# Two half-filled products of an expert's gate and up, placed on the two halves of TensorE's array

## The chip, the cores and the metric

The kernel runs on one core of a Trainium2 chip. The metric is the time of one execution on the device in microseconds (us), the median of several. The core has five engines that run their own instruction streams and meet through semaphores: TensorE (PE in the profile, with its weight loads as PEld), VectorE (DVE), ScalarE (ACT), GpSimd (POOL) and SyncE (SP), which only starts transfers.

## The reference, cut to what matters

A small language model of one layer: an embedding with rounded weights, attention by distances, and a mixture of 16 experts with a shared one. The last part is the one that the change touches. Each expert takes its 2048 best-scored tokens (`capacity`), of 192 numbers each, and has 768 hidden units.

```python
n = b * l
x = hidden_states.reshape(n, d)                      # 16384 x 192
scores = jax.nn.sigmoid(x @ gate_weight.T)
capacity = math.ceil(n / E * TOP_K)                  # 2048
topk_score, topk_ids = jax.lax.top_k(scores.T, capacity)
xg = x[topk_ids]
gate = jax.nn.silu(jnp.einsum('ecd,efd->ecf', xg, Wg))
up = jnp.einsum('ecd,efd->ecf', xg, Wu)
out = jnp.einsum('ecf,edf->ecd', gate * up, Wd)
out = out * topk_score[..., None]
y = jnp.zeros((n, d), x.dtype).at[topk_ids.reshape(-1)].add(out.reshape(-1, d))
```

## The kernel before

**Stages.** The program runs one stage behind another: constants and weight stacks, embedding and projections, attention, scores, the shared expert, the choice of tokens, and the experts, which take the time from about 1700 us to the end. In the experts stage a block is 512 tokens (`BLOCK`, four tiles of 128) of one expert; there are 16 experts of four blocks, 64 blocks in all. A block's hidden units are done in six slices of 128 (`f` from 0 to 5), so there are 384 slices.

**Numbers as two halves.** Float32 values are kept as a high and a low part in float16. A token has 192 numbers, so it fills one and a half rows of the 128 partitions. `CHUNKS` lists the five products that make up one gate or up slice, as pairs of a weight chunk and a token chunk. Weight chunk 0 is the high part of numbers 0 to 127; chunk 1 is the high part of numbers 128 to 191, twice, on partitions 0 to 63 and 64 to 127; chunks 2 and 3 are the same of the low part. Token chunk 0 is the high part of numbers 0 to 127, chunk 1 holds the high part of numbers 128 to 191 on partitions 0 to 63 and their low part on 64 to 127, chunk 2 is the low part of numbers 0 to 127. In the fourth product, (3, 1), the upper 64 partitions multiply a low part by a low part.

**The order on TensorE.** It is written out by hand in `step` of `experts`. Each slice is `gate_up` (line 980: five products into the bank `g_ps`, five into `u_ps`, each 128 x 128 weights on 512 token columns), then perhaps a job for the next expert's weights or token ids, then `down` of the slice before (12 products of 192 columns into `y_ps`), then perhaps another job. In slice 3 `turn` (line 972) transposes the next block's token rows into chunks (`c_ps`), 12 transposes of 128 columns, and ScalarE's `keep_chunks` (line 1009) copies them to memory, two blocks in turn. The jobs are the transposes of gate's and up's weights (line 1853, eight), those of the down weights (line 1859, four, of 128 and 64 partitions by turns) and some products for the token ids.

**Who waits for whom.** ScalarE's `activate` reads `g_ps` into `silu`, VectorE's `hidden` multiplies it by `u_ps` into `h_ps`; ScalarE then writes `h_hi`, VectorE `rest` writes `h_lo`, and `down` reads both. `gate_up` waits for `silu_done` of the slice before ahead of its first product (the bank `g_ps` must have been read) and for `h_done` ahead of up's first (the same for `u_ps`).

Of the kernel before, what the change touches and what calls it, by code (L numbers as in the profile page):

```python
# [22 lines left out]
F16 = mybir.dt.float16  # L23
# [3 lines left out]
P = 128  # L27
D = 192
REST = D - P
# [5 lines left out]
SPLIT = 64.0  # L35

CHUNKS = ((0, 0), (1, 1), (2, 0), (3, 1), (0, 2))
EPS = 1e-5
QMAX = 127.0
ROUND = 1.5 * 2.0 ** 23  # L40
# [4 lines left out]
class At:  # L45


    def __init__(self, turn, period, c):
        self.turn, self.period, self.c = turn, period, c
# [20 lines left out]
def run_steps(eng, n, lead, lag, period, step):  # L70

    low = -(-(lag + 3) // period) * period
    high = max((n - lead) // period * period, 0)
    if high - low < 2 * period:
        low = high = n
    for i in range(-lead, low):
        step(At(0, period, i))
    if high > low:
        with eng.Fori(low // period, high // period) as turn:
            for c in range(period):  # L80
                step(At(turn, period, c))
    for i in range(high, n + lag):
        step(At(0, period, i))


def need(eng, sem, value, apart=None):

    if not isinstance(value, int) or value > 0:  # L90
        eng.wait_ge(sem, value)
        if apart is not None and not isinstance(value, int):
            eng.sem_inc(apart, 1)
# [41 lines left out]
def make_constants(nc, top, ws_dram, x_dram, dims):  # L135
# [10 lines left out]
    with Mem(nc, "const") as m:  # L146
# [7 lines left out]
        @block.sync  # L154
        def _(sp):
            sp.dma_start(rows[:], x_dram).then_inc(loaded, 16)
            sp.dma_start(k["ws"][:], ws_dram.to_broadcast([P, 1])).then_inc(loaded, 16)
# [11 lines left out]
        def _(dve):  # L169
            nc.vector.memset(k["eps"][:], EPS)  # L170
            dve.wait_ge(loaded, 32)
# [92 lines left out]
def embed_and_project(nc, k, dims, emb, wqkv, stack_dram, v_dram, h_dram):  # L264
# [6 lines left out]
    with Mem(nc, "emb") as m:  # L271
# [164 lines left out]
        def _(act):  # L436
# [52 lines left out]
            def step(i):  # L489
                deviations(i.back(1))  # L490
                keep_queries(i.back(4))
                keep_values(i.back(4))
                split(i.back(1))
                keep_chunks(i.back(2))
                keep_squares(i.back(5))
# [4 lines left out]
        def _(pe):  # L500
            pe.wait_ge(set_up, 2)

            def step(i):
# [10 lines left out]
                if t.live(NB):  # L514
# [3 lines left out]
                    for half, n in ((0, P), (1, REST)):  # L518
                        for c, (w, x) in enumerate(CHUNKS):
                            last = pe.matmul(q_ps[a][0:n, half, :], wqkv[:, w, half * P:half * P + n], chunks[:, a, x, :],  # L520
                                             start=c == 0, stop=c == len(CHUNKS) - 1)
                    last.then_inc(q_mm, 1)
                    need(pe, v_done, t.times(1, -1))
                    for s in range(STEPS):
                        for c, (w, x) in enumerate(CHUNKS):
                            last = pe.matmul(v_ps[a][:, s, :], chunks[:, a, x, s * P:(s + 1) * P], wqkv[:, w, D:2 * D],
                                             start=c == 0, stop=c == len(CHUNKS) - 1)
                    last.then_inc(v_mm, 1)
# [45 lines left out]
def attention(nc, k, dims, w_out, b_out, mv, stack_dram, v_dram, h_dram, h1_dram):  # L574
# [17 lines left out]
    with Mem(nc, "att") as m:  # L592
# [116 lines left out]
        def _(pe):  # L709
# [64 lines left out]
            def project(r):  # L774
                if r.live(NB):
# [5 lines left out]
                    for s in range(STEPS):  # L781
                        for c, (w, x) in enumerate(CHUNKS):
                            pe.matmul(x_ps[:, s * D:(s + 1) * D], chunks[:, x, s * P:(s + 1) * P], w_out[:, w, :],
# [117 lines left out]
        def _(act):  # L901
# [30 lines left out]
            def step(i):  # L932
                bulk(i, 0)
                keep_chunks(i.back(post))
                keep_out(i.back(out))
                bulk(i, 1)
# [5 lines left out]
BLOCK = TILES * P  # L942


class FeedForward:
# [6 lines left out]
    def __init__(self, nc, m, nf, y_done, turns=True):  # L952

        self.nc, self.nf, self.y_done = nc, nf, y_done
        self.silu = m.sb("silu", [P, 2, BLOCK], F32)
        self.h_hi = m.sb("h_hi", [P, 3, BLOCK], F16)
        self.h_lo = m.sb("h_lo", [P, 3, BLOCK], F16)
        if turns:
            self.chunks = m.sb("chunks", [P, 2, 3, BLOCK], F16)
            self.c_ps = m.ps("c_ps", [P, 4, BLOCK], F16)  # L960
        self.g_ps, self.u_ps, self.h_ps = m.bank("g_ps"), m.bank("u_ps"), m.bank("h_ps")
        self.y_ps = m.ps("y_ps", [P, 2, 512], F32)
        (self.turned, self.chunks_done, self.g_mm, self.u_mm, self.silu_done, self.h_done, self.hi_done,
         self.lo_done, self.down_mm) = (m.sem(x) for x in (
             "turned", "chunks_done", "g_mm", "u_mm", "silu_done", "h_done", "hi_done", "lo_done", "down_mm"))
# [5 lines left out]
    def turn(self, pe, b, n, rows, eye):  # L971

        if b.live(n):
            need(pe, self.chunks_done, b.times(1, 0))
            for t in range(TILES):
                for c in range(3):
                    last = pe.transpose(self.c_ps[:, c, t * P:(t + 1) * P], rows(b, t)[:, c * P:(c + 1) * P], eye[:])  # L977
            last.then_inc(self.turned, 1)

    def gate_up(self, pe, b, n, f, wg, wu, chunks):  # L980

        if not b.live(n):
            return
        nf = self.nf
        need(pe, self.silu_done, b.times(nf, f))
        for ps, w, done in ((self.g_ps, wg, self.g_mm), (self.u_ps, wu, self.u_mm)):
            if ps is self.u_ps:
                need(pe, self.h_done, b.times(nf, f))
            for c, (s, x) in enumerate(CHUNKS):
                last = pe.matmul(ps[:], w[:, s, f * P:(f + 1) * P], chunks[:, x, :],  # L990
                                 start=c == 0, stop=c == len(CHUNKS) - 1)
            last.then_inc(done, 1)

    def down(self, pe, b, n, f, wd):

# [15 lines left out]
    def keep_chunks(self, act, b, n):  # L1011
        if b.live(n):
            act.wait_ge(self.turned, b.times(1, 1))
            need(act, self.u_mm, b.times(self.nf, -self.nf))
            self.nc.scalar.copy(self.chunks[:, b.slot(2)], self.c_ps[:, 0:3, :]).then_inc(self.chunks_done, 1)

    def activate(self, act, b, n, f):
        if not b.live(n):
# [948 lines left out]
```

## Time and profile before

| | |
|---|---|
| median of 3 runs | 3052.99 us (3052.63 to 3055.32) |
| span of the profiled execution | 3052.3 us |
| TensorE busy, whole span | 2724.6 us (89%) |
| VectorE, ScalarE, GpSimd busy | 2143.7, 1652.7, 1089.2 us |
| experts, from 1700 us on: TensorE busy | 1320.24 of 1352.00 us |

The span is the time from the first to the last instruction of one profiled execution; the runs are timed without the profiler, and their median lies 0.7 us above the span. In the rows a matmul is named by its line, its output tile and its inputs. A form such as 64*128 is the part of the array that it uses, rows by columns, and 128x512 its output. A row that merges several instructions gives the start of the first and the time to the end of the last; since matmuls overlap in the records, the time that one takes in a dense stream is read from start to start. "PEclk" is the clock granted to TensorE as a share of full speed.

### The profile page before, as it was taken

Reading aid. Unit: us, or ns where it says so; the run is one execution under the profiler, and the core shown is the slowest. Engines: PE = TensorE matmul, PEld = TensorE weight load, DVE = VectorE, ACT = ScalarE, POOL = GpSimd, SP = SyncE. Lnnn points to the kernel's source line nnn. Section 1 sums busy time; section 2 is a strip of 40 time slices with the busy share of each in tenths; the row PEclk is TensorE's granted clock in tenths of the full one; section 3 lists DMA queues with packets and bytes.
Section 4 is the critical chain, followed back from the end, with each engine's and each line's share of the span. In section 5 each row is a group of like instructions: output and inputs, shape, how many; then the busy total and the mean of one; then the engine's idle time right before and its main releaser. Section 6 shows DMA issues by size and latency. Waiting matters only on the chain. (4 is left out here: it accounts for less than half of the span.)

```text
span 3052.3 us, 72517 instructions
## 1 busy us (share of the span) xinstructions
PE 2724.6 (89%) x24856; PEld 1767.0 (58%) x24856; DVE 2143.7 (70%) x5245; ACT 1652.7 (54%) x2266; POOL 1089.2 (36%) x1326
## 2 busy tenths in 40 slices
PE   4888699888988855899957999999999999999997
PEld 2555256565665645566634666666666666666664
DVE  5887789888988756688855666566666656666653
ACT  3777599888988934333323444444444444444443
POOL 4777111111111134000003544545554455445553
PEclk9999699999999975899977999999999999999999
DMA  3666565555455359322312333322332233223322
GB/s 92 186 190 182 126 130 134 123 121 132 127 121 125 85 164 320 112 79 84 86 56 51 63 60 64 62 47 52 65 63 60 59 66 60 38 61 62 64 43 22
DMA packets 249044, 292.64 MB, mean 96 GB/s; under 512 B 45472, under 2 KB 222896, under 8 KB 248752
## 3 DMA queue, kind: packets, MB, share of 16 engines
q1 hardware_dynamic: 193456, 223.61, 26.2%
q0 software_dynamic: 55296, 65.05, 12.6%
q8 instruction: 193, 3.16, 0.4%
q14 instruction: 99, 0.81, 0.1%
HBM read 172.68 MB, written 103.28 MB: 90 GB/s over the span
## 5 line engine op out<-in xcount | busy, mean ns | idle before, releaser
L1036 DVE SCALAR_TENSOR_TENSOR experts_h_ps<-experts_u_ps,experts_silu 128x512 f32<-128x512 f32 x384 | 268.1, 698 | 357.7 <-PE experts_u_ps L990 325.5
L1026 ACT CAST experts_h_hi<-experts_h_ps 128x512 f16<-128x512 f32 x384 | 224.7, 585 | 503.9 <-DVE experts_h_ps L1036 493.9
L990 PE MATMUL experts_g_ps<-experts_chunks,experts_wg 128*128 128x512 f16 x1920 | 481.2, 381 | 14.3 <-issue 12.7
L990 PE MATMUL experts_u_ps<-experts_chunks,experts_wu 128*128 128x512 f16 x1920 | 482.1, 382 | 0.0
L1699 POOL DMA_INDIRECT out<-experts_y,experts_ids x256 | 407.5, 1592 | 193.5 <-DVE experts_y L1817 125.4
L830 DVE TENSOR_SCALAR att_dist<-att_d_ps 128x384 f32<-128x384 f32 x768 | 389.4, 546 | 84.0 <-PE att_d_ps L719 50.4
L1005 PE MATMUL experts_y_ps<-experts_wd,experts_h_hi 128*128 128x192 f16 x3072 | 413.0, 247 | 1.2 <-DVE experts_h_lo L1044 1.2
L1005 PE MATMUL experts_y_ps<-experts_wd,experts_h_lo 128*128 128x192 f16 x1536 | 378.2, 246 | 0.0
L1023 ACT ACTIVATE experts_silu<-experts_g_ps 128x512 f32<-128x512 f32 x384 | 229.1, 597 | 267.3 <-PE experts_g_ps L990 267.3
L1044 DVE TENSOR_TENSOR experts_h_lo<-experts_h_ps,experts_h_hi 128x512 f16<-128x512 f32 x384 | 264.1, 688 | 115.5 <-ACT experts_h_hi L1026 115.0
L1679 POOL DMA_INDIRECT experts_rows<-packs,experts_ids x256 | 253.6, 990 | 219.8 <-issue 148.8
L990 PEld LDWEIGHTS experts_u_ps<-experts_chunks,experts_wu 128*128 128x128 f16 x1920 | 189.1, 98 | 230.2 <-issue 6.4
L1005 PEld LDWEIGHTS experts_y_ps<-experts_wd,experts_h_hi 128*128 128x128 f16 x3072 | 273.1, 98 | 57.6 <-DVE experts_h_lo L1044 6.1
L718 PE MATMUL att_d_ps<-att_moving,att_fixed 128*128 128x256 f16 x768 | 215.6, 299 | 69.7 <-DMA att_fixed<-stack 25.8
L990 PEld LDWEIGHTS experts_g_ps<-experts_chunks,experts_wg 128*128 128x128 f16 x1920 | 179.9, 98 | 161.5 <-issue 19.1
L915 ACT ACTIVATE att_dist<-att_dist 128x4608 f32<-128x4608 f32 x64 | 257.5, 4048 | 25.4 <-DVE att_dist L830 25.3
L645 POOL CAST att_pack<-att_att 128x384 f16<-128x384 f32 x64 | 32.2, 502 | 657.8 <-DVE att_att L847 657.8
L918 ACT ACTIVATE att_dist<-att_dist 128x4608 f32<-128x4608 f32 x64 | 257.2, 4049 | 0.2
L718 PEld LDWEIGHTS att_d_ps<-att_moving,att_fixed 128*128 128x128 f16 x768 | 76.7, 100 | 178.8 <-DVE att_dist L830 97.8
L719 PE MATMUL att_d_ps<-att_moving,att_fixed 128*128 128x128 f16 x768 | 174.2, 235 | 0.0
L1688 POOL COPY experts_parts<-experts_parts 128x128 f16<-128x128 f16 x192 | 51.7, 297 | 326.7 <-DVE experts_parts_d L1753 326.1
L326 POOL DMA_INDIRECT emb_row<-in_L_tok_weight,emb_picked x128 | 125.3, 979 | 71.7 <-POOL emb_picked L323 48.5
(235 smaller groups left out, 5337.5 us busy)
## 6 DMA issues: line engine op xcount, KB each, us to landing
att_moving<-stack SPq DMA_DIRECT2D x128, 192.0 KB
att_fixed<-stack SPq DMA_DIRECT2D x256, 96.0 KB
values<-emb_vals SPq DMA_DIRECT2D x64, 204.0 KB
att_vals<-values SPq DMA_DIRECT2D x64, 204.0 KB
h<-emb_h SPq DMA_DIRECT2D x64, 192.0 KB
att_hb<-h SPq DMA_DIRECT2D x64, 192.0 KB
h<-att_h SPq DMA_DIRECT2D x64, 192.0 KB
gates_h<-h SPq DMA_DIRECT2D x32, 384.0 KB, 3.9
```

Source lines behind the costliest of these rows:

```text
L718: pe.matmul(d_ps[h % 3][:, 0:SEQ], fixed[:, a, h, 0:P], moving[:, a, h, :], start=True, stop=True)
L830: nc.vector.tensor_scalar(dist[i.slot(R)][:, h, :], d_ps[h % 3][:, 0:W], 0.0, None, ALU.min).then_inc(clamped, 1)
L915: nc.scalar.activation(whole, whole, ACT.Sqrt, scale=-2.0).then_inc(rooted, 1)
L918: nc.scalar.activation(whole, whole, ACT.Exp, scale=-float(HD) ** -0.5).then_inc(exped, 1)
L990: last = pe.matmul(ps[:], w[:, s, f * P:(f + 1) * P], chunks[:, x, :], start=c == 0, stop=c == len(CHUNKS) - 1)
L1005: last = pe.matmul(self.y_tile(t), h[:, f % 3, cols], wd[:, f, part, :], start=f == 0 and c == 0 and t % 2 == 0, stop=f == self.nf - 1 and ...
L1023: self.nc.scalar.activation(self.silu[:, s], self.g_ps[:], ACT.Silu, scale=1.0 / SPLIT).then_inc(self.silu_done, 1)
L1026: self.nc.scalar.copy(self.h_hi[:, f % 3], self.h_ps[:]).then_inc(self.hi_done, 1)
L1036: self.nc.vector.scalar_tensor_tensor(out=self.h_ps[:], in0=self.u_ps[:], scalar=1.0 / SPLIT, in1=self.silu[:, s], op0=ALU.mult, op1=ALU.m ...
L1044: self.nc.vector.tensor_tensor(self.h_lo[:, f % 3], self.h_ps[:], self.h_hi[:, f % 3], ALU.subtract).then_inc(self.lo_done, 1)
L1679: nc.gpsimd.indirect_dma_start(out=rows[:, a, s, :], out_offset=None, in_=pack_dram, in_offset=bass.IndirectOffsetOnAxis(ap=ids[:, t.slot( ...
L1699: nc.gpsimd.indirect_dma_start(out=out_dram, in_=y[:, a, s, :], in_offset=None, compute_op=ALU.add, out_offset=bass.IndirectOffsetOnAxis(a ...
```

## The change

`gate_up` now has a second form for the experts. Gate's and up's fourth products shrink to the 64 partitions that matter: gate's uses weights and tokens on partitions 0 to 63, up's those on 64 to 127. They are issued one behind the other, after gate's four whole products and ahead of up's four, into their two banks. Up's half needs the tokens' high part of numbers 128 to 191 on partitions 64 to 127, which no chunk had; `turn` makes a fourth chunk for it, numbers 64 to 191 of the high part, by four more transposes, and the copy of the chunks is a third longer. The wait for `h_done` now stands ahead of the pair. The shared expert keeps the old form.

```diff
+PAIRED = ((0, 0), (1, 1), (2, 0), (0, 2))
...
+        self.whole = CHUNKS
         if turns:
-            self.chunks = m.sb("chunks", [P, 2, 3, BLOCK], F16)
+            self.whole = PAIRED
+            self.chunks = m.sb("chunks", [P, 2, 4, BLOCK], F16)
...
-                for c in range(3):
-                    last = pe.transpose(self.c_ps[:, c, t * P:(t + 1) * P], rows(b, t)[:, c * P:(c + 1) * P], eye[:])
+                for c, at in enumerate((0, P, 2 * P, REST)):
+                    last = pe.transpose(self.c_ps[:, c, t * P:(t + 1) * P], rows(b, t)[:, at:at + P], eye[:])
...
+        for c, (s, x) in enumerate(PAIRED):
+            pe.matmul(self.g_ps[:], wg[:, s, cols], chunks[:, x, :], start=c == 0, stop=False)
+
+        need(pe, self.h_done, b.times(nf, f))
+        pe.matmul(self.g_ps[:], wg[0:REST, 3, cols], chunks[0:REST, 1, :], start=False, stop=True).then_inc(self.g_mm, 1)
+        pe.matmul(self.u_ps[:], wu[REST:P, 3, cols], chunks[REST:P, 3, :], start=True, stop=False)
+        for c, (s, x) in enumerate(PAIRED):
+            last = pe.matmul(self.u_ps[:], wu[:, s, cols], chunks[:, x, :], start=False, stop=c == len(PAIRED) - 1)
+        last.then_inc(self.u_mm, 1)
...
-            self.nc.scalar.copy(self.chunks[:, b.slot(2)], self.c_ps[:, 0:3, :]).then_inc(self.chunks_done, 1)
+            self.nc.scalar.copy(self.chunks[:, b.slot(2)], self.c_ps[:]).then_inc(self.chunks_done, 1)
```

On TensorE a slice and the down products behind it stood like this in the experts stage before (output tiles and sizes, `g_ps` gate, `u_ps` up, `y_ps` down):

```order
L990 MATMUL experts_g_ps<-experts_chunks,experts_wg 128x512 x5
L990 MATMUL experts_u_ps<-experts_chunks,experts_wu 128x512 x5
L1005 MATMUL experts_y_ps<-experts_wd,experts_h_hi 128x192 x2
L1005 MATMUL experts_y_ps<-experts_wd,experts_h_lo 128x192
L1005 MATMUL experts_y_ps<-experts_wd,experts_h_hi 128x192 x2
L1005 MATMUL experts_y_ps<-experts_wd,experts_h_lo 128x192
```

The same place in the changed kernel, with one product of 512 columns for each half of the array in the middle, followed a few rows on by the transposes of `turn` and the next slice:

```order
L1001 MATMUL experts_g_ps<-experts_chunks,experts_wg 128x512 x4
L1004 MATMUL experts_g_ps<-experts_chunks,experts_wg 128x512
L1005 MATMUL experts_u_ps<-experts_chunks,experts_wu 128x512
L1007 MATMUL experts_u_ps<-experts_chunks,experts_wu 128x512 x4
L1021 MATMUL experts_y_ps<-experts_wd,experts_h_hi 128x192 x2
```

The number of products is the same, ten; the fourth of gate moved to the end of gate's, that of up to the front of up's, so that both are neighbours. In `turn` (the token rows into `c_ps`), with the job behind it, the row counts 12 before:

```order
L977 MATMUL experts_c_ps<-top_eye16,experts_rows 128x128 x12
L1867 MATMUL experts_shared<-experts_own,experts_reach 128x512
```

and 16 now:

```order
L980 MATMUL experts_c_ps<-top_eye,experts_rows 128x128 x16
L1883 MATMUL experts_shared<-experts_own,experts_reach 128x512
```

Nothing else moved on TensorE; the four further transposes stand in the same place, in slice 3.

## Rows read from the trace of the kernel before

**Rows 1.** The page, its first part: busy time, share, instructions

```profile
PE 2724.6 (89%) x24856; PEld 1767.0 (58%) x24856; DVE 2143.7 (70%) x5245; ACT 1652.7 (54%) x2266; POOL 1089.2 (36%) x1326
```

**Rows 2.** Windows, core 0: busy us and instructions of each engine, clock, DMA

```profile
1700.00:3052.00 1352.00, 1320.24 (x10349) 846.55 (x10346) 847.52 (x1781) 580.99 (x1050) 675.62 (x655) 0.99 0.30 56
```

**Rows 3.** Waits of TensorE from 1700 us on: total, times, longest

```profile
PE experts_g_ps L990 <- issue: 12.7, 5, 2.8
PE experts_y_ps L1005 <- DVE experts_h_lo L1044: 1.2, 1, 1.2
```

**Rows 4.** Timeline of TensorE, a plain slice: start us, us, work

```profile
2340.96 1.24 PE L990 MATMUL experts_g_ps<-experts_chunks,experts_wg 128*128 128x512 f16 x5
2342.03 1.24 PE L990 MATMUL experts_u_ps<-experts_chunks,experts_wu 128*128 128x512 f16 x5
2343.11 0.33 PE L1005 MATMUL experts_y_ps<-experts_wd,experts_h_hi 128*128 128x192 f16 x2
...
2344.10 1.24 PE L990 MATMUL experts_g_ps<-experts_chunks,experts_wg 128*128 128x512 f16 x5
```

**Rows 5.** The page, its costliest groups: busy us, mean ns, idle before

```profile
L1026 ACT CAST experts_h_hi<-experts_h_ps 128x512 f16<-128x512 f32 x384 | 224.7, 585 | 503.9 <-DVE experts_h_ps L1036 493.9
L990 PE MATMUL experts_g_ps<-experts_chunks,experts_wg 128*128 128x512 f16 x1920 | 481.2, 381 | 14.3 <-issue 12.7
```

**Rows 6.** Timeline, TensorE and its loads, around the down weights' transposes

```profile
2305.14 0.65 PE L1859 MATMUL experts_shared<-top_eye,experts_parts_d 128*128 128x128 f16 x4
...
2305.29 0.39 PEld L1859 LDWEIGHTS experts_shared<-top_eye,experts_parts_d 64*128 64x128 f16 x3 [0.26 <-issue]
...
2305.72 0.34 PE L1005 MATMUL experts_y_ps<-experts_wd,experts_h_hi 128*128 128x192 f16 x2
```

**Rows 7.** Timeline of TensorE, transposes in one shape

```profile
2301.55 0.61 PE L1853 MATMUL experts_shared<-top_eye,experts_parts 128*128 128x128 f16 x8
2301.99 0.33 PE L1005 MATMUL experts_y_ps<-experts_wd,experts_h_hi 128*128 128x192 f16 x2
...
2333.99 0.83 PE L977 MATMUL experts_c_ps<-top_eye,experts_rows 128*128 128x128 f16 x12
2334.66 1.03 PE L990 MATMUL experts_g_ps<-experts_chunks,experts_wg 128*128 128x512 f16 x4
```

**Rows 8.** Timeline of TensorE in the embedding, from 158 and from 158.72 us

```profile
158.01 1.37 PE L520 MATMUL emb_q_ps<-emb_chunks,first_wqkv 128*128 128x256 f16 x10
...
158.65 0.73 PE L520 MATMUL emb_q_ps<-emb_chunks,first_wqkv 128*64 128x256 f16 x5
...
159.31 0.92 PE L526 MATMUL emb_v_ps<-first_wqkv,emb_chunks 128*128 128x192 f16 x9
```

**Rows 9.** Timeline of TensorE in the attention, four column tiles

```profile
602.83 0.64 PE L742 MATMUL att_o_ps<-att_dist,att_vals 128*32 128x256 f32 x8
603.29 0.40 PE L746 MATMUL att_o_ps<-att_e,att_vals 128*32 128x128 f32 x8
603.51 0.40 PE L750 MATMUL att_o_ps<-att_dist,att_vals 128*32 128x128 f32 x8
```

**Rows 10.** Timeline of TensorE, products of one column with whole weight loads

```profile
2379.86 0.17 PE L1873 MATMUL experts_shared<-experts_hundred,experts_past 128*128 128x1 f16 x1
2379.89 0.16 PE L1874 MATMUL experts_shared<-experts_one,experts_earlier 128*128 128x1 f16 x1
```

**Rows 11.** Timeline, the copy of the chunks and the work behind it

```profile
2334.86 1.44 ACT L1015 COPY experts_chunks<-experts_c_ps 128x1536 f16<-128x1536 f16 x1 [0.29 <-PE experts_c_ps L977]
...
2337.07 0.70 DVE L1036 SCALAR_TENSOR_TENSOR experts_h_ps<-experts_u_ps,experts_silu 128x512 f32<-128x512 f32 x1 [1.78 <-PE experts_u_ps L990]
...
2337.81 1.24 PE L990 MATMUL experts_g_ps<-experts_chunks,experts_wg 128*128 128x512 f16 x5
```

**Rows 12.** Timeline, a block in which VectorE prepares ids

```profile
2347.50 0.69 DVE L1036 SCALAR_TENSOR_TENSOR experts_h_ps<-experts_u_ps,experts_silu 128x512 f32<-128x512 f32 x1
...
2347.70 1.24 PE L990 MATMUL experts_g_ps<-experts_chunks,experts_wg 128*128 128x512 f16 x5
```

More of the change, by code:

```diff
@@ L985, in gate_up @@
         need(pe, self.silu_done, b.times(nf, f))
[L986 to L992, printed above, removed]
+        cols = slice(f * P, (f + 1) * P)
+        if self.whole is CHUNKS:
+            for ps, w, done in ((self.g_ps, wg, self.g_mm), (self.u_ps, wu, self.u_mm)):
+                if ps is self.u_ps:
+                    need(pe, self.h_done, b.times(nf, f))
+                for c, (s, x) in enumerate(CHUNKS):
+                    last = pe.matmul(ps[:], w[:, s, cols], chunks[:, x, :],
+                                     start=c == 0, stop=c == len(CHUNKS) - 1)
+                last.then_inc(done, 1)
+            return
+        for c, (s, x) in enumerate(PAIRED):
+            pe.matmul(self.g_ps[:], wg[:, s, cols], chunks[:, x, :], start=c == 0, stop=False)
+        need(pe, self.h_done, b.times(nf, f))
+        pe.matmul(self.g_ps[:], wg[0:REST, 3, cols], chunks[0:REST, 1, :], start=False, stop=True).then_inc(self.g_mm, 1)
[3 more added lines that the diff above has]
+        last.then_inc(self.u_mm, 1)
     def down(self, pe, b, n, f, wd):
```

## The prediction, made before the changed kernel ran

> **What bounds the kernel now.** I read the busy shares first, then the windows, the waits, and last the start times in the timeline. The span is 3052.3 us and TensorE has the largest share, 2724.6 us [rows 1]. The change touches only the expert stage, so what matters is that stage's own balance: from 1700 to 3052 us TensorE is busy for 1320.24 of 1352.00 us at a granted clock of 0.99, VectorE for 847.52, ScalarE for 580.99 [rows 2]. Of the 32 us without a matmul the waits give 12.7 us to five stops with no releaser and 1.2 us to one wait for `experts_h_lo` [rows 3]; the rest are pieces too short for that view. So each nanosecond that TensorE's stream gains or loses in this stage is a nanosecond of the kernel, as long as the other engines still arrive in time.
>
> A busy share says nothing here about how tight the stream is, since the matmul records overlap (five products of 512 columns are a row of 1.24 us, but the next row starts 1.07 or 1.08 us after it). I therefore read start against start. One slice without extra work runs gate 2340.96, up 2342.03, down 2343.11, next gate 2344.10 [rows 4]: 3.14 us, of which gate and up take 1.075 us each, or 0.215 to 0.216 us for each product of 512 columns. That is a dense stream: nothing but columns. A product of 64 partitions costs the same there as one of 128, since the fourth ones cannot be told from the rest.
>
> **What the change removes.** Of two fourth products in a slice, one is laid beside the other. There are 1920 products in each of gate and up, five a slice, so 384 slices [rows 5]. The stage now issues as many products as before; only their place in the array and their order are different. If the pair costs what one product costs, a slice loses 0.216 us, and 384 slices 82.9 us.
>
> **What it adds in each slice.** Both products of the pair use 64 rows of the array where the products before and behind use 128. The question that decides the case is what TensorE pays for going into that shape and out again. The kernel before has such places. The transposes of the down weights (L1859) alternate between 128 and 64 rows, four to a job. They start at 2305.14 and the next work starts at 2305.72 [rows 6]. Transposes that keep one shape take 0.055 us each: eight from 2301.55 to 2301.99 [rows 7]. Two of 128 columns and two of 64 should take 0.11 and 0.055 us, 0.165 us together; they take 0.58. The 0.415 us belongs to two trips into the 64-row shape and out again, 0.21 us a trip. The weight loads show where: the first 64-row load starts 0.26 us after the load engine went idle, at 2305.29, which is 0.15 us after the transpose ahead of it started and not 0.055 us [rows 6]. In the stream it would have been issued ahead, beneath the running product. [...]
>
> Narrower columns tell the same. In the embedding, five products of 256 columns in full shape start at 158.01, five in the 128*64 shape at 158.65, the next full ones at 159.31 [rows 8]. At 0.108 us each (half of 0.215) five are 0.54 us, so going in costs 0.10 and coming out with what follows 0.12 us. [...] The length of the product ahead (64 or 128 columns in one case, 256 in the other) makes no visible difference. Going in is 0.15 - 0.055 = 0.095 in the one and 0.10 in the other. [...]
>
> [...]
>
> Do the two halves run beside each other? No row of before has two row halves. The nearest has four column tiles: eight float32 pieces of 256 columns (four tiles, two passes) start at 602.83, eight of 128 columns at 603.29, the next eight at 603.51 [rows 9]. Eight of 256 columns in a row would need 0.86 us even at the 16-bit price; these take 0.46. Twice the 0.22 of the 128-column ones is 0.44, and the 0.02 us over that is 0.007 us for each of the three further tiles. So different tiles of one shape overlap, with that offset. The upper end for the offset is about 0.03 us, the spacing at which products with a full weight load of 128 columns each follow one another (2379.86, 2379.89) [rows 10]; the lower end is zero. I take 0.007, because it is from the only rows with different tiles.
>
> [...]
>
> A slice: two products now 0.432 us; the pair 0.216 + 0.007 + 0.195 = 0.418 us. Gain 0.014 us, times 384 is 5.4 us.
>
> **What it adds in each block.** The fourth token chunk needs four more transposes in `turn`, in each of the 64 blocks (384 slices by six). Twelve start at 2333.99 and the gate behind them at 2334.66 [rows 7], 0.056 us each. 4 x 64 x 0.056 = 14.3 us, all in the same dense stream. Nothing hides them.
>
> ScalarE's copy of the chunks grows from 1536 to 2048 columns. It takes 1.44 us now and a cast of 512 columns 585 ns [rows 5, 11], so 0.83 ns for each further column: 0.43 us, after which `silu` of slice 4 starts. In the block shown the copy starts at 2334.86 and ends at 2336.30, and `h_ps` runs from 2337.07 to 2337.77 [rows 11]. If all of the 0.43 us came through, `h_ps` would end at 2338.20. TensorE wants it ahead of the next slice's pair, 2337.81 plus four products, 2338.67. Near 0.5 us is left, so I price it at nothing; without that cover it would be 64 x 0.43 = 27.5 us.
>
> **The wait that moves.** `h_done` of the slice before is now waited for after four gate products, not five, 0.22 us earlier, with the pair, up's four products and the down product queued behind it. The tightest row is a block in which VectorE prepares ids: `h_ps` runs 2347.50 to 2348.19, and gate starts at 2347.70 [rows 12], up 1.08 us later. The new point is 2347.70 + 0.86 = 2348.56, still 0.37 us after it. Gate's last product ends 0.1 us later than before, up's 0.014 us earlier, and `h_ps` waits for up: nothing moves there.
>
> **Sum.** -5.4 + 14.3 = +8.9 us on the span of 3052.3, which is 0.7 us under the median of 3052.99 us. Forecast 3062 us. From the ends: round trip 0.19 and no offset gives 0.026 us a slice, -10 + 14.3 = +4.3 us, 3057 us; round trip 0.22 and offset 0.03 gives a loss of 0.034, +13.1 + 14.3 = +27.4 us, 3080 us.
>
> **Rivals.** (a) The shape changes are free for products as long as these, because 512 columns give time to load ahead. Then 0.216 - 0.007 = 0.209 us a slice, 80.3 us, less 14.3: -66 us, 2987 us. It would be the pairing at its full worth. For it: no row has a change behind 512 columns. Against it: the price is the same behind 64, 128 and 256 columns, and 256 columns are already longer than the price itself. It decides as soon as a trip costs under 0.17 us (0.209 less 14.3/384), where the kernel is no slower. 5 in 100. [...]
> (b) A trip at the cheap end, 0.19 us or a little under: 3055 to 3059 us, no change that can be told. For it: it lies at the edge of what starts rounded to 0.01 us allow in [rows 6]; against it: both places, [rows 6, 8], read 0.20 or more. 22 in 100.
> (c) The halves do not overlap: 0.216 - 0.007 more a slice, +80.3 us, 3142 us. For it: row halves both write all 128 partitions of PSUM in one stretch, which the four column tiles don't; against it: they write different banks. 7 in 100.
> (d) ScalarE's longer copy takes the place of TensorE as the bound around slices 4 and 5: up to 27.5 us more, 3089 us. Against it the 0.5 us of margin. 4 in 100.
> The forecast itself: 62 in 100.
>
> **Numbers.** A measurement of this kernel tells about 0.2%, 6 us, from no change. Faster is (a) and a rest: 0.06. Same is (b) and the near edge of the forecast, 0.24. Slower is the rest, 0.70. The range leaves out (a), (c) and (d) and spans the bounds of the forecast and of (b): 3055 to 3079.
>
> **What the trace after would show.** Gate's four products, then about 0.1 us in which the load engine is idle, two 64*128 loads close together, two matmuls within 0.01 us of one another, 0.1 us more ahead of up's first full load; a plain slice of 3.13 us, start to start, against 3.14; sixteen transposes in 0.89 us; a copy of 1.87 us; waits of TensorE for `h_ps` still near zero. The forecast is wrong if the second half starts 0.2 us behind the first, if a full load stands beneath the pair, or if the plain slice is under 3.08 or over 3.18 us.

## The result, and the profile after

The changed kernel takes 3066.25 us (median of 6 runs, 3061.06 to 3070.24) against 3054.15 us for the kernel before on the same chips (6 runs, 3052.42 to 3058.30). The ratio is 1.0038, with a 95% interval of 1.0027 to 1.0050: 11.6 us slower (8 to 15). The prediction was 3062 us, 8.9 us slower.

The page of the profiled execution, its span and the busy times:

```profile
span 3063.8 us, 73029 instructions
...
PE 2729.3 (89%) x25112; PEld 1703.9 (56%) x25112; DVE 2144.3 (70%) x5245; ACT 1681.2 (55%) x2266; POOL 1086.7 (35%) x1326
```

The span grew by 11.5 us; TensorE is busy for 4.7 us more (11.7 more in the experts, less ahead of them), its weight loads for 63 us less. That last number is no gain: the loads overlap the matmuls either way (in the experts stage 1320.24 us of matmuls and 846.55 of loads in 1352.00 us before [rows 2], 1331.94 and 791.91 in 1364.00 us after). The windows row of the experts stage (columns as in [rows 2]):

```profile
1700.00:3064.00 1364.00, 1331.94 (x10574) 791.91 (x10572) 847.76 (x1779) 607.49 (x1050) 671.96 (x655) 0.99 0.31 56
```

TensorE is still busy for all but 32 us of the stage, as in [rows 2]. ScalarE's 27 us more are the longer copies. The waits of TensorE in this stage, the rows that answer to [rows 3]:

```profile
PE experts_g_ps L1001 <- issue: 12.6, 5, 2.8
PE experts_y_ps L1021 <- DVE experts_h_lo L1060: 1.2, 1, 1.2
```

They are the same to 0.1 us. So nothing was turned into a wait of TensorE on another engine: the loss lies inside the stream. (The load engine's own waits name `h_ps` ahead of gate's half 12 times, 5.1 us in all. That is 0.42 us each, which is also what its row shows ahead of a pair where it waits for nothing, further down; no time was added there.) The timeline of TensorE around one slice and the `turn` behind it (start, us, work), against [rows 4] and [rows 7]:

```profile
2310.84 1.03 PE L1001 MATMUL experts_g_ps<-experts_chunks,experts_wg 128*128 128x512 f16 x4
2311.80 0.39 PE L1004 MATMUL experts_g_ps<-experts_chunks,experts_wg 64*128 64x512 f16 x1
2311.80 0.39 PE L1005 MATMUL experts_u_ps<-experts_chunks,experts_wu 64*128 64x512 f16 x1
2312.12 1.04 PE L1007 MATMUL experts_u_ps<-experts_chunks,experts_wu 128*128 128x512 f16 x4
...
2312.99 0.33 PE L1021 MATMUL experts_y_ps<-experts_wd,experts_h_hi 128*128 128x192 f16 x2
...
2313.98 1.06 PE L980 MATMUL experts_c_ps<-top_eye,experts_rows 128*128 128x128 f16 x16
2314.88 1.03 PE L1001 MATMUL experts_g_ps<-experts_chunks,experts_wg 128*128 128x512 f16 x4
```

Read start against start. Four gate products take 0.96 us; three of them are 0.647, which leaves 0.313 for the fourth and the way into the 64-row shape: 0.097 over a plain 0.216. The two halves start together (2311.80 both). From the pair to up's first whole product it is 0.32 us: 0.216, and 0.10 over it. Up's four take 0.87 us and not 0.863. The slice ends, with its down products, at 2313.98, 3.14 us after it began, exactly what the slice of [rows 4] took. The time of one product has been saved and nothing is won. Behind it sixteen transposes take 0.90 us where twelve took 0.67 [rows 7].

The weight loads of such a pair (the bracket is the idle time of the load engine before):

```profile
2301.32 0.09 PEld L1004 LDWEIGHTS experts_g_ps<-experts_chunks,experts_wg 64*128 64x128 f16 x1 [0.42 <-issue]
2301.33 0.09 PEld L1005 LDWEIGHTS experts_u_ps<-experts_chunks,experts_wu 64*128 64x128 f16 x1
2301.64 0.55 PEld L1007 LDWEIGHTS experts_u_ps<-experts_chunks,experts_wu 128*128 128x128 f16 x4 [0.23 <-issue]
```

Both half loads are issued within 0.01 us, but only 0.42 us after the load engine's last work, and the next whole load again 0.23 us after theirs. [rows 6] showed such a gap, of 0.26 us, at the down weights' job. In the slice shown above the load of the first down product, behind whole products, runs ahead: it starts at 2312.78, 0.21 us before its product. Gate's half load starts at 2311.79, 0.01 us or less before its product, and up's first whole load at 2312.11, likewise.

The copy of the chunks (shortest, median and longest duration in ns):

```profile
L1031 ACT COPY experts_chunks<-experts_c_ps x64: 1865/1865/1866, 1633.7 to 3019.1; 128x2048 f16<-128x2048 f16 x64
```

The chunk transposes also measure the stage block by block. The same two transposes four blocks apart (one expert) start, in the kernel before and in the changed one, at:

```profile
2375.83 0.83 PE L977 MATMUL experts_c_ps<-top_eye,experts_rows 128*128 128x128 f16 x12
...
2462.19 0.83 PE L977 MATMUL experts_c_ps<-top_eye,experts_rows 128*128 128x128 f16 x12
```

```profile
2380.62 1.06 PE L980 MATMUL experts_c_ps<-top_eye,experts_rows 128*128 128x128 f16 x16
...
2467.79 1.06 PE L980 MATMUL experts_c_ps<-top_eye,experts_rows 128*128 128x128 f16 x16
```

86.36 and 87.17 us: 0.203 us a block, 13.0 us over 64. I use this reading for single microseconds below, because the sum over the stage also holds five stops of TensorE of 2 to 3 us (12.7 us in [rows 3]), and what they cost differs from run to run. Each stop stands in a block of its own. Behind some stops the granted clock falls for a stretch, to 0.51 of full speed in the first row below; behind others it stays, at 1.00 in the second. These are two stretches of the kernel before, a microsecond or two behind its second and its third stop (columns as in [rows 2]; the number behind POOL's is the clock):

```profile
2144.60:2148.00 3.40, 3.40 (x15) 1.91 (x14) 0.91 (x3) 0.69 (x2) 0.52 (x2) 0.51 0.40 109
2322.00:2325.50 3.50, 3.50 (x26) 2.11 (x24) 2.38 (x6) 1.50 (x3) 0.52 (x2) 1.00 0.55 154
```

In the kernel before, the block with a stop is 2.5 us longer than its like where the clock stayed, and 4.3 to 4.6 us where it fell, which it did behind four stops of the five: 20.3 us in all. In the changed kernel it fell behind four too, for 20.9 us in all. Why TensorE stops there, and what decides whether the clock falls, the runs don't show.

The stages ahead of the experts move as well. The first and the last chunk transpose start at 1634.1 and 3007.2 us before and at 1631.8 and 3018.8 us after: in the two profiled executions the experts cost 13.9 us more, and 2.3 us of it was given back ahead of them, by chance as far as the traces show.

### The profile page after: what moved, and what is told of

It reads as the page before. It is cut to its first block and busy times, and to the rows that moved or that the text cites. A ratio compares the mean times of both kernels' runs of the same rounds, so it can differ in the third digit from the quotient of the medians.

```text
span 3063.8 us, 73029 instructions
## 1 busy us (share of the span) xinstructions
PE 2729.3 (89%) x25112; PEld 1703.9 (56%) x25112; DVE 2144.3 (70%) x5245; ACT 1681.2 (55%) x2266; POOL 1086.7 (35%) x1326
## 5 line engine op out<-in xcount | busy, mean ns | idle before, releaser
L1001 PE MATMUL experts_g_ps<-experts_chunks,experts_wg 128*128 128x512 f16 x1536 | 398.5, 382 | 14.6 <-issue 12.6
L1007 PE MATMUL experts_u_ps<-experts_chunks,experts_wu 128*128 128x512 f16 x1536 | 401.8, 384 | 0.0
L1007 PEld LDWEIGHTS experts_u_ps<-experts_chunks,experts_wu 128*128 128x128 f16 x1536 | 119.4, 98 | 180.3 <-issue 90.4
L1001 PEld LDWEIGHTS experts_g_ps<-experts_chunks,experts_wg 128*128 128x128 f16 x1536 | 142.5, 98 | 116.4 <-issue 19.0
L1021 PEld LDWEIGHTS experts_y_ps<-experts_wd,experts_h_lo 128*128 128x128 f16 x1536 | 150.5, 98 | 0.1
```

The lines of the kernel that those rows point to most:

```text
L1001: pe.matmul(self.g_ps[:], wg[:, s, cols], chunks[:, x, :], start=c == 0, stop=False)
L1007: last = pe.matmul(self.u_ps[:], wu[:, s, cols], chunks[:, x, :], start=False, stop=c == len(PAIRED) - 1)
L1021: last = pe.matmul(self.y_tile(t), h[:, f % 3, cols], wd[:, f, part, :], start=f == 0 and c == 0 and t % 2 == 0, stop=f == self.nf - 1 and ...
```

## The experiments

The first five of the ten runs take a part of the change or its price by itself; the others use what they showed. Times of the kernel before are those of the same chips. Each run was also read like the two fences above, over four blocks with no stop between them; a stage has sixteen such stretches, one for each expert. The down weights' job is in fifteen of them only, as the last expert turns no weights for a next one, so the runs that edit this job are counted times fifteen for it.

| run | four blocks, us | against before, in the stage | by the medians of the runs |
|---|---|---|---|
| before | 86.36 | | |
| changed kernel | 87.17 | +13.0 | +12.1 |
| chunk without the pair | 87.25 | +14.2 | +9.6 |
| pair without the chunk | 86.27 | -1.4 | -1.9 |
| both halves on the same rows | 91.37 | +80.2 | +78.5 |
| one trip, nothing paired | 91.37 | +80.2 | +79.0 |
| two pairs in one trip | 92.34 | +95.7 | +91.8 |
| down job grouped | 85.10 | -18.9 | -21.3 |
| down job padded | 84.17 | -32.9 | -43.0 |
| changed kernel, down job padded | 84.98 | -19.9 | -24.3 |
| down job padded, float32 | 84.01 | -35.3 | -39.7 |
| down job padded, embedding's queries whole | 84.17 | -32.9 | -41.9 |

**The chunk without the pair.** Both fourth products whole again, in the places of the changed kernel:

```diff
-        pe.matmul(self.g_ps[:], wg[0:REST, 3, cols], chunks[0:REST, 1, :], start=False, stop=True).then_inc(self.g_mm, 1)
-        pe.matmul(self.u_ps[:], wu[REST:P, 3, cols], chunks[REST:P, 3, :], start=True, stop=False)
+        pe.matmul(self.g_ps[:], wg[:, 3, cols], chunks[:, 1, :], start=False, stop=True).then_inc(self.g_mm, 1)
+        pe.matmul(self.u_ps[:], wu[:, 3, cols], chunks[:, 1, :], start=True, stop=False)
```

> The changed kernel with both fourth products whole again, in the same places: no shape changes, but the fourth token chunk is made and copied. Theory (TensorE's stream alone sets the stage): four transposes of 0.056 us in 64 blocks, +14.2 us on the kernel before, and the longer copy costs nothing. Rival (ScalarE's copy or the moved wait is on the path too): more than 16 us over before, up to 14 + 27.

Measured: 3062.83 us against 3053.24, ratio 1.0030 (1.0017 to 1.0043), 5 to 13 us slower. That is a little under the 14.2 expected. Its timeline, the chunk transposes four blocks apart:

```profile
2381.02 1.06 PE L980 MATMUL experts_c_ps<-top_eye,experts_rows 128*128 128x128 f16 x16
...
2468.27 1.06 PE L980 MATMUL experts_c_ps<-top_eye,experts_rows 128*128 128x128 f16 x16
```

87.25 us, 0.222 us a block over before, which is four transposes of 0.056 us and no more, 14.2 us over 64 blocks. The blocks show the term at full size; the runs, with their stops, show it at 9.6 with an interval that ends just short of it. In this run's profiled execution the clock fell behind two of the five stops, where before it fell behind four, and the stops cost 15.7 us in place of 20.3: 4.6 us, the size of what is missing from 14.2. That the timed runs differ from before for the same reason is likely and not shown. The rival, that the copy or the moved wait costs on top, is out: nothing exceeds the transposes.

**The pair without the chunk.** 12 transposes and the short copy as before; up's half takes what lies on partitions 64 to 127 of chunk 1, the low part of the tokens in place of the high one:

```diff
-                for c, at in enumerate((0, P, 2 * P, REST)):
+                for c, at in enumerate((0, P, 2 * P)):
...
-        pe.matmul(self.u_ps[:], wu[REST:P, 3, cols], chunks[REST:P, 3, :], start=True, stop=False)
+        pe.matmul(self.u_ps[:], wu[REST:P, 3, cols], chunks[REST:P, 1, :], start=True, stop=False)
```

> The changed kernel without the fourth chunk: up's half reads partitions 64 to 127 of chunk 1, so it multiplies other data. 12 transposes a block as before. Theory (read from the starts of the changed kernel's trace: 0.096 in, 0.003 between the halves, 0.103 out, 0.011 lost behind it): a slice is 0.0025 us shorter than before, -1 us in all. Rival (the prediction's sizes, 0.195 for both ways and 0.007): -5.4 us. Rival (something beside the stream costs): slower than before.

Measured: 3051.30 us against 3053.24, ratio 0.9993 (0.9984 to 1.0002): no difference that can be told. The interval, -4.9 to +0.6 us, holds the -1 of the theory and not the -5.4 of the prediction's sizes, by little. The blocks say it more clearly:

```profile
2375.87 0.83 PE L980 MATMUL experts_c_ps<-top_eye,experts_rows 128*128 128x128 f16 x12
...
2462.14 0.83 PE L980 MATMUL experts_c_ps<-top_eye,experts_rows 128*128 128x128 f16 x12
```

86.27 against 86.36 us: 0.022 us a block, 1.4 us over 64, where the prediction's sizes ask for 5.4. This run and the one before it add up to the changed kernel (-1.4 + 14.2 = 12.8 against 13.0).

**Both halves on the same rows.** As the run before, but up's half uses partitions 0 to 63 too, the same half of the array as gate's:

```diff
-        pe.matmul(self.u_ps[:], wu[REST:P, 3, cols], chunks[REST:P, 1, :], start=True, stop=False)
+        pe.matmul(self.u_ps[:], wu[0:REST, 3, cols], chunks[0:REST, 1, :], start=True, stop=False)
```

> As the run without the fourth chunk, but both half products use partitions 0 to 63, so they can't lie beside each other; the trip into the 64-row shape and out stays. Theory (the two halves overlap wholly in the changed kernel): 0.216 - 0.003 = 0.213 us a slice more than the run without the fourth chunk, +82 us, so about +81 over before. Rival (the halves hardly gain from being on two halves): about the same as that run.

Measured: 3131.70 us against 3053.24, ratio 1.0257 (1.0243 to 1.0271), +78 us; against the run without the chunk, +80 (82 expected). The timeline of a slice:

```profile
2299.76 1.03 PE L1001 MATMUL experts_g_ps<-experts_chunks,experts_wg 128*128 128x512 f16 x4
2300.72 0.39 PE L1004 MATMUL experts_g_ps<-experts_chunks,experts_wg 64*128 64x512 f16 x1
2300.95 0.38 PE L1005 MATMUL experts_u_ps<-experts_chunks,experts_wu 64*128 64x512 f16 x1
2301.26 1.04 PE L1007 MATMUL experts_u_ps<-experts_chunks,experts_wu 128*128 128x512 f16 x4
2302.13 0.28 PE L1869 MATMUL experts_shared<-top_eye,experts_parts 128*128 128x128 f16 x2
```

The second half now starts 0.23 us behind the first, not with it. Over four blocks the run is 5.10 us longer than the one before, 0.2125 us for each of 24 slices. So in the changed kernel the two halves do overlap wholly, and that is worth all it was meant to be.

**One trip, nothing paired.** The kernel before; only gate's fourth product uses 64 partitions:

```diff
+                rows = REST if s == 3 and ps is self.g_ps and self.nf == 6 else P
-                last = pe.matmul(ps[:], w[:, s, f * P:(f + 1) * P], chunks[:, x, :],
+                last = pe.matmul(ps[:], w[0:rows, s, f * P:(f + 1) * P], chunks[0:rows, x, :],
```

> The kernel before with one edit: gate's fourth product uses 64 partitions, the fifth behind it is whole as all others. One trip into the 64-row shape and out in each slice, with a product of 512 columns on either side, and nothing saved. Theory: 0.096 + 0.103 + 0.011 = 0.210 us, times 384, +80.6 us. The prediction's price: 0.195 x 384 = +74.9 us. Rival (a change is free between products of 512 columns): 0.

Measured: 3132.26 us against 3053.24, ratio 1.0265 (1.0251 to 1.0279), +79 us by the medians, 81 by the ratio. By the four blocks it is 5.01 us over 24 slices, 0.209 us each. The timeline of a slice:

```profile
2305.40 1.45 PE L991 MATMUL experts_g_ps<-experts_chunks,experts_wg 128*128 128x512 f16 x5
2306.69 1.24 PE L991 MATMUL experts_u_ps<-experts_chunks,experts_wu 128*128 128x512 f16 x5
2307.76 0.33 PE L1006 MATMUL experts_y_ps<-experts_wd,experts_h_hi 128*128 128x192 f16 x2
```

Gate takes 1.29 us where five plain products take 1.07 or 1.08 [rows 4]; up behind it takes 1.07 as ever. The rival that a change of shape is free between products of 512 columns is dead. A trip costs 0.21 us, and a product costs 0.216. That is why the pair earns nothing; the loss of the changed kernel is then the four transposes.

**Two pairs in one trip.** The changed kernel with the pair issued twice (both fourth products are added twice):

```diff
+        pe.matmul(self.g_ps[:], wg[0:REST, 3, cols], chunks[0:REST, 1, :], start=False, stop=False)
+        pe.matmul(self.u_ps[:], wu[REST:P, 3, cols], chunks[REST:P, 3, :], start=True, stop=False)
         pe.matmul(self.g_ps[:], wg[0:REST, 3, cols], chunks[0:REST, 1, :], start=False, stop=True).then_inc(self.g_mm, 1)
-        pe.matmul(self.u_ps[:], wu[REST:P, 3, cols], chunks[REST:P, 3, :], start=True, stop=False)
+        pe.matmul(self.u_ps[:], wu[REST:P, 3, cols], chunks[REST:P, 3, :], start=False, stop=False)
```

> The changed kernel with the pair issued twice, one behind the other, so both fourth products are added twice. It prices a further pair inside a trip that is paid already. Theory (the way in and out is paid once a trip, whatever stands in it): 0.216 + 0.003 to 0.226 us a slice over the changed kernel, +83 to +87 us, 3150 us. Rival (the loss belongs to each pair): 0.42 us a slice, +161 us.

Measured: 3146.18 us against 3054.41, ratio 1.0301 (1.0284 to 1.0318). Less the changed kernel's 1.0038 that is 80 us, half of what the rival asks. By the four blocks it is 5.17 us over 24 slices, 0.215 us each or 82.7 us in all, at the lower end of the 83 to 87 expected. Its timeline:

```profile
2302.58 0.39 PE L1005 MATMUL experts_u_ps<-experts_chunks,experts_wu 64*128 64x512 f16 x1
2302.80 0.38 PE L1006 MATMUL experts_g_ps<-experts_chunks,experts_wg 64*128 64x512 f16 x1
2302.80 0.38 PE L1007 MATMUL experts_u_ps<-experts_chunks,experts_wu 64*128 64x512 f16 x1
2303.11 1.04 PE L1009 MATMUL experts_u_ps<-experts_chunks,experts_wu 128*128 128x512 f16 x4
```

The second pair comes 0.22 us behind the first, and up's whole products 0.31 us behind that pair, while in the changed kernel they came 0.32 us behind the only one. This difference places the missing hundredths: the first product after a change of shape takes 0.01 us longer than one in the middle of a stretch. A trip is therefore, as an estimate from these starts, about 0.096 us in, 0.01 for the first product inside, 0.09 out and 0.01 for the first product outside, 0.21 us together. For the last term the timelines to 0.01 us are weak alone (0.87 against 0.863 us for up's four); it is also what the one-trip run leaves, 0.209 less the other three.

**The trips that were there already.** If a trip costs 0.2 us wherever TensorE bounds, the kernel before has some to give: the down weights' job makes two [rows 6]. First the order alone:

```diff
-                    for part in range(2):
-                        for half, rows_n in halves:
+                    for half, rows_n in halves:
+                        for part in range(2):
```

> The kernel before with one edit: in the job that turns the down weights, the two transposes of 128 partitions come first and the two of 64 behind them, instead of by turns. One trip a job in place of two, in 96 jobs, about 86 of them inside the dense stream. Theory (each trip into the 64-row shape and out costs about 0.2 us wherever it stands): -0.2 x 86 to 96, -17 to -19 us. Rival (the 0.58 us of such a job are something of the transposes themselves): 0.

Measured: 3036.30 us against 3057.56, ratio 0.9924 (0.9911 to 0.9938), 19 to 27 us faster. The job and the down products behind it:

```profile
2307.02 0.44 PE L1859 MATMUL experts_shared<-top_eye,experts_parts_d 128*128 128x128 f16 x4
2307.38 0.34 PE L1005 MATMUL experts_y_ps<-experts_wd,experts_h_hi 128*128 128x192 f16 x2
```

0.36 us in place of the 0.58 of [rows 6]: one trip less. Four blocks hold six such jobs and are 1.26 us shorter, 0.21 us a job, 18.9 us in the stage against the 17 to 19 expected; the runs show a little more. Exchanging two loops gives more than the change costs.

Then no change of shape at all. The second half's unused 64 partitions are zeroed once, and it is turned on all 128 (the loops stay exchanged, and VectorE's copy picks its columns from a wider row):

```diff
+            nc.vector.memset(parts_d[REST:P, :, 1], 0.0)
...
-                            last = pe.transpose(turned[:, part, half * P:half * P + rows_n],
-                                                parts_d[0:rows_n, what % 2, half, part, :], k["eye16"][0:rows_n, 0:rows_n])
+                            last = pe.transpose(turned[:, part, half * P:(half + 1) * P],
+                                                parts_d[:, what % 2, half, part, :], k["eye16"][:])
```

> The kernel before with one edit: the down weights' second half is transposed on all 128 partitions, 64 of them zeros, so the job keeps the shape. Four transposes of 0.056 us, 0.22 us a job in place of 0.58, in 96 jobs, some 86 of them in the dense stream. Theory: -0.36 x 86 to 96, -31 to -35 us, 3020 us. Rival (another engine is late as soon as TensorE is faster): less than half of it, with new waits of TensorE for h_ps or h_lo.

Measured: 3014.61 us against 3057.56, ratio 0.9860 (0.9845 to 0.9875), 38 to 47 us faster, above the 31 to 35 expected. The job:

```profile
2309.78 0.39 PE L1860 MATMUL experts_shared<-top_eye,experts_parts_d 128*128 128x128 f16 x4
2310.00 0.33 PE L1005 MATMUL experts_y_ps<-experts_wd,experts_h_hi 128*128 128x192 f16 x2
```

0.22 us, four plain transposes. And its chunk transposes four blocks apart:

```profile
2314.14 0.83 PE L977 MATMUL experts_c_ps<-top_eye,experts_rows 128*128 128x128 f16 x12
...
2398.31 0.83 PE L977 MATMUL experts_c_ps<-top_eye,experts_rows 128*128 128x128 f16 x12
```

84.17 us, 2.19 less than before, 0.365 us for each of six jobs, 32.9 us in the stage. That is what was expected, and it lies below the interval of the runs. In the profiled executions another 4.7 us come from the stops, which cost 15.6 us here and 20.3 before, as the clock fell behind two of them and not four; together that is all but a few tenths of the 37.9 us between the spans, 3014.4 and 3052.3. Some more is on the other side: the medians of the kernel before lay between 3053.2 and 3057.6 us, and the highest is the one that this run is held against. What moved it stays open. The kernel beats both versions of the case.

**The same edit on the changed kernel.**

> The changed kernel with the same edit to the down weights' job. Theory: the two costs are independent, +13 - 33, about -20 us against the kernel before. Rival (the pair's trips and the job's trips share something): the same edit is worth clearly less here.

Measured: 3033.31 us against 3057.56, ratio 0.9923 (0.9908 to 0.9937), 24 us faster than before (20 expected). Its chunk transposes:

```profile
2322.77 1.06 PE L980 MATMUL experts_c_ps<-top_eye,experts_rows 128*128 128x128 f16 x16
...
2407.75 1.06 PE L980 MATMUL experts_c_ps<-top_eye,experts_rows 128*128 128x128 f16 x16
```

84.98 us, 1.38 less than before, exactly +0.81 of the changed kernel and -2.19 of the edit, and 19.9 us in the stage. The two costs are independent, and the pair is no better a bargain next to a job without trips.

**Shorter still.** The padded job with plain products into float32, 64 columns for the second half:

```diff
+                            last = pe.matmul(wide[:, part, half * P:half * P + rows_n], parts_d[:, what % 2, half, part, :],
+                                             k["eye16"][:, 0:rows_n], start=True, stop=True)
```

> As the padded run on the kernel before, but with plain products by the unit matrix into float32, where the second half needs only 64 columns: 2 x 0.056 + 2 x 0.028, 0.17 us a job in place of 0.22. Theory: 0.055 us x 96, 5 us less than the padded run; VectorE's copy from float32 is longer by some 0.1 us a job, which is covered. Rival (that copy, with the next job of TensorE behind it, is on the path): no better than the padded run or slower.

Measured: 3017.82 us against 3057.56, ratio 0.9865 (0.9845 to 0.9884), the same as the padded run. By the four blocks (84.01) it is 2.4 us ahead, half of the 5 expected. The waits of the load engine for `h_lo` in the padded run and in this one:

```profile
PEld experts_y_ps L1005 <- DVE experts_h_lo L1044: 8.4, 31, 1.4
```

```profile
PEld experts_y_ps L1005 <- DVE experts_h_lo L1044: 14.0, 39, 1.4
```

VectorE is late more often, 5.6 us more in these waits. What made it late can be seen in one block of four, where its copy of the down weights (line 1791) stands right ahead of `h_lo`. The padded run and then this one:

```profile
1902.30 0.34 DVE L1791 COPY experts_wd<-experts_shared 128x384 f16<-128x384 f16 x1
1903.29 0.23 PEld L1005 LDWEIGHTS experts_y_ps<-experts_wd,experts_h_hi 128*128 128x128 f16 x2 [0.21 <-DVE experts_h_lo L1044]
```

```profile
1909.14 0.54 DVE L1791 CAST experts_wd<-experts_shared 128x384 f16<-128x384 f32 x1
1910.33 0.11 PEld L1005 LDWEIGHTS experts_y_ps<-experts_wd,experts_h_hi 128*128 128x128 f16 x2 [0.47 <-DVE experts_h_lo L1044]
```

From float32 the copy takes 0.20 us more (0.1 was expected), `h_lo` comes that much later, and `down` waits for it. Of the stretch's four blocks this one is 0.09 us longer than in the padded run (20.32 against 20.23 us), while the other three are shorter by what their jobs save. So the rival, that the copy is on the path, holds in one block of four.

**A trip where TensorE is not the bound.** In the padded kernel, the embedding's queries are computed 128 columns wide, and the 128*64 shape of [rows 8] goes:

```diff
-                            last = pe.matmul(q_ps[a][0:n, half, :], wqkv[:, w, half * P:half * P + n], chunks[:, a, x, :],
+                            last = pe.matmul(q_ps[a][:, half, :], wqkv[:, w, half * P:half * P + P], chunks[:, a, x, :],
```

> The padded run with one more edit, in the embedding: the queries' second half, 64 columns wide, is computed 128 columns wide, so that the 128*64 shape is not used; 64 trips of 0.21 us less. TensorE is not the bound there (it idled 52.6 us ahead of the transposes, waiting for GpSimd's emb_pack). Theory (a trip costs only where TensorE's stream sets the time): within 2 us of the padded run, 3015 us. Rival (a trip costs everywhere): 13 us less.

Measured: 3012.47 us against 3054.41, ratio 0.9859 (0.9843 to 0.9876), against 0.9860 for the padded run: nothing that can be told, where the rival asked for 13 us less. The group of TensorE that waits in the embedding, in the padded run and then in this one (busy, mean ns, idle before and its releaser):

```profile
L511 PE MATMUL emb_chunk_ps<-top_eye,emb_pack 128*128 128x128 f16 x384 | 33.1, 223 | 55.0 <-POOL emb_pack L334 55.0
```

```profile
L511 PE MATMUL emb_chunk_ps<-top_eye,emb_pack 128*128 128x128 f16 x384 | 33.4, 225 | 66.1 <-POOL emb_pack L334 65.9
```

TensorE's trips became TensorE's waiting for GpSimd, 11 us more of it for 64 trips of 0.21 us. The same 0.2 us that costs everything in the experts costs nothing here.

## Why the prediction came out as it did, step by step

- **The bound** held. TensorE's stream sets the experts stage before and after: it is busy for 1320.24 of 1352.00 us and for 1331.94 of 1364.00, with the waits unchanged to 0.1 us.
- **A product of 64 partitions costs as much as one of 128**: true, but not for the reason given. The five products of [rows 4] all use 128 partitions, so they can't show it. The run with two pairs does: its second pair of 64-partition products is 0.22 us behind the first, and a whole product of 512 columns takes 0.216.
- **The halves overlap.** Held; they start together, within 0.01 us, and the run with both halves on the same rows prices it at 80 us, against 80.3 in the prediction's rival (c). That rival is out. The offset between them was put at 0.007 us, from column tiles; by the same run, 0.216 less 0.2125 us, it is 0.003 or 0.004.
- **The way in and out of the shape**: the term that was mis-sized. It was put at 0.195 us a slice, and at 0.19 at the lower end of the range; no run shows either, and the run with one trip measured 0.209. The way in was right, 0.097 against 0.095; the way out was put at 0.10, as my estimate, and is 0.10 and 0.01 more on the first product behind it. The rows had said so: [rows 6] gave 0.21 a trip and [rows 8] 0.22. I left the hundredth above 0.195 out for products of 512 columns, which was an estimate, and the run with one trip has it between just such products. The first product after each change takes 0.01 us longer, inside (0.32 against 0.31 us, the run with two pairs) and, by what the run with one trip leaves, outside. The gain of a slice was put at 0.014 us and is 0.004 (1.4 us over 384). Over 384 slices the trip was 5.4 us too cheap and the offset gave 1.5 us back, 4 us of the forecast in all.
- **The four transposes**, 14.3 us: held, 0.222 us a block in the run with the chunk alone.
- **The copy on ScalarE**: 1.865 us against the 1.87 forecast, and covered: from 1700 us on no wait of TensorE names it. Rival (d) is out.
- **The moved wait**: the matmuls wait for `h_ps` nowhere in the stage, as forecast, and the 12 waits of the load engine that name it are no longer than its idle time ahead of every other pair.
- **The sum**: +8.9 forecast, +13.0 by the blocks, +11.6 by the runs. The difference between the first two is the trip and the offset above. That the runs come nearer to the forecast than the blocks is luck: their interval, 8 to 15 us, holds both, and the profiled executions owe it to the 2.3 us ahead of the experts. Rival (a), the free change, is answered by the run with one trip; (b) stood at the cheap end of the trip and the trip was at the dear one.
- The signs named for the trace: the half loads stand side by side and the sixteen transposes take 0.90 us, as said to 0.01. The plain slice is 3.14 us and not 3.13. The load engine is idle for 0.42 us ahead of the pair and not 0.1: it is the matmuls that lose 0.1 us there.

## What to carry to other kernels

Placing half-filled products side by side paid here only by what is left after the trip into the smaller shape and out, 0.21 us, as much as one product of 512 columns (0.216); by these numbers it needs two or more pairs a trip to earn anything (an estimate: a second pair here cost 0.215 us and no second trip, but it replaced nothing). Before adding such a trip, look for those that are in a dense stream already: transposes of 64 partitions that alternate with 128, grouped by shape or padded with zeros, gave 19 and 33 us of the stage here with a few lines. And price a trip by the stage: 64 trips fewer in the embedding, where TensorE waits 55.0 us for GpSimd, made no difference that can be told (0.9859 against 0.9860).

When two places in a trace both read more for an operation than the clean model of it, keep the reading; the part explained away was the part that was missing.

## What the runs showed that I had not expected

The first product after a change of shape is 0.01 us longer even at 512 columns (0.32 against 0.31 us behind one pair and behind two). And the five stops of TensorE in the experts stage do not cost the same from run to run: behind some the granted clock falls (to 0.51 in the stretch above), and the block is then some 2 us longer again (4.3 to 4.6 us over its like against 2.5). So a term of ten microseconds was easier to read over four blocks of one trace than from the medians of 6 to 16 runs: 87.25 against 86.36 us, where the runs left 5 to 13.
